# Linear attention in a long kernel: keys pipelined over groups with their sums in strips of the array, queries with one narrow reciprocal a group

## The chip, the cores and the metric

The kernel runs as one program on one core of a Trainium2 chip. The metric is the device time of one execution in microseconds (us); below it is better. Three runs of the kernel before took 4917.1 us in the median (4913.69 to 4922.7).

## The reference, cut to what matters

The program computes two layers of a small transformer for 4096 tokens of 256 numbers. The change lies in the first part, a linear attention with 16 heads of 16 numbers and 64 random features a head:

```python
xn = layernorm(x)                        # folded in by the kernel's keys stage
q, k, v = split(xn @ w_qkv.T, 3)         # heads of 16
q_f = elu(einsum('bhnd,hdf->bhnf', q, proj)) + 1.0
k_f = elu(einsum('bhnd,hdf->bhnf', k, proj)) + 1.0
kv = einsum('bhnf,bhnd->bhfd', k_f, v)
attn = einsum('bhnf,bhfd->bhnd', q_f, kv)
z = 1.0 / (einsum('bhnf,bhf->bhn', q_f, k_f.sum(axis=2)) + 1e-8)
x = layernorm(xn + (attn * z) @ w_out.T + b_out) * gamma + beta
```

`elu(t) + 1` is computed as max(t, 0) + exp(-relu(-t)). Everything is f32. What follows (experts, feed forward, latent attention, two layers of windowed attention) isn't touched.

## The kernel before

The tokens are worked in NG = 8 groups of 512 (SUB = 4 tiles of 128). The program is a row of stages with a barrier between them. Each stage writes out, for each engine by hand, the order of its instructions, and every step waits on semaphores that count finished steps of other engines. SyncE issues all loads and stores of a stage in one order. An f32 matmul is executed as two instructions, each with its own weight load.

**Keys** (`linear_attention_keys`). For each group: VectorE takes statistics (L211, L215), GpSimd the reciprocal root (L198, L200), VectorE normalises into `xn` (L221), TensorE transposes (L302), ScalarE copies to `xnT` (L258), both are stored for the next stages; TensorE makes k (L309), ScalarE copies it (L263). Then for each of the 4 tiles: v (L314), and features by two matmuls of 512 columns (L322) whose weights are k and whose moving operand is `projbd`, a block-diagonal copy of the projections with 32 nonzero rows for each 128 columns. ScalarE makes -relu(-t) (L269) and its exponential (L272), VectorE joins them to `kf` (L237). The sums over tokens are 8 matmuls a tile (L287): weights `kf` of a pair of heads, 128 columns, moving operand `v1`, 34 columns: the pair's v and a one for each head, so the counts come with the sums. The loop over groups is a hardware loop of two groups; a group's statistics, transposes and k come when the one before is through.

**Queries** (`linear_attention_queries`). A group is two quads of 4 pairs of heads. TensorE makes q (L620), and per quad features (L633: 4 matmuls of 32 rows and 512 columns, one for each row strip of the array), denominators `dp` (L645) and numerators `np_` (L650), 4 matmuls each of 128 rows and 32 weight columns, one for each column strip. `count` repeats a head's counts 16 times, so `dp` has the denominator on each of the 128 rows and 512 columns. ScalarE copies it (L596), VectorE inverts all of it (L500) and multiplies (L505), TensorE applies w_out (L662), VectorE adds the residual (L515) and normalises, GpSimd scales with gamma and beta (L465, L470). SyncE's order is the store of y of group g-2 (L424), then the loads of `xnT` and `xn` of group g+2 (L409, L412).

## Time and profile before

| | us |
|---|---|
| three runs, median | 4917.1 |
| profiled execution | 4892.4 |
| its span | 4890.7 |
| keys stage, 17.4 to 269.8 | 252.4 |
| queries stage, 269.8 to 503.5 | 233.7 |

Mean duration of one instruction (ns) in the two stages, from the groups of instructions by line:

| engine | keys | queries |
|---|---|---|
| ScalarE | relu 598, exp 621, xnT copy of 256 columns 385, kT copy 597 | relu 603, exp 644, qT copy 600, den 687 |
| VectorE | kf 686, v copy of 256 columns 422, statistics 4 x (412 + 158), normalisation 4 x 411 | qf 683, attT 692, r 686, statistics 4 x (414 + 157), normalisation 4 x 409 |
| GpSimd | 201 + 1014 | 2347, 2365, 2346, and 203 + 1018 |

VectorE's and GpSimd's instructions are pipelined: busy time over count is some 5% below the mean (64 qf are 40.9 us busy).

How to read the rows further down. In the tables by window the columns are the window and its length in us, then for each engine the busy time and in brackets the number of its instructions: PE (TensorE matmuls), PEld (TensorE weight loads), DVE (VectorE), ACT (ScalarE), POOL (GpSimd); then the granted clock of TensorE (1.00 is 2.4 GHz, 0.50 is 1.2 GHz, between them a mean), the share of the DMA engines, and GB/s. In the order of time a row merges neighbours of one line: start, the time they cover, engine, line, names, shape, count, and in brackets how long the engine had been idle and for whom. In a matmul's shape 32*128 is rows x weight columns, and 32x512 the moving operand. The end of a matmul row holds about 0.2 us until the result stands, so spacings are read from starts.

### The profile page before, as it was taken

What the parts mean: (1) busy time and instruction counts of PE and PEld (TensorE: products, weight loads), DVE (VectorE), ACT (ScalarE), POOL (GpSimd) and SP (SyncE); (2) the same over time, 40 slices, a digit from 0 to 9 for tenths busy, and PEclk for the clock granted to TensorE, in tenths of its full rate; (3) what the DMA queues carried; (4) which work ended last, traced back from release to release, by engine and by line L of the source; (5) the groups of instructions that cost most, each with busy time, mean ns of one, the idle gap of its engine ahead of it and who ended that gap; (6) DMA issues with size and microseconds to landing.
All of it is one profiled execution on the core that took longest, in us unless ns stands there. A gap on an engine that the chain in (4) does not pass through costs nothing. (4 is left out here: it accounts for less than half of the span.)

```text
span 4890.7 us, 92857 instructions
## 1 busy us (share of the span) xinstructions
PE 4313.6 (88%) x33986; PEld 2679.3 (55%) x33986; DVE 2434.9 (50%) x6853; ACT 2702.5 (55%) x4720; POOL 2428.0 (50%) x2035
## 2 busy tenths in 40 slices
PE   7965798978599999999999999977999797999799
PEld 4532344643166666666666666654666454666455
DVE  2346453336344444444444444306898333888532
ACT  3443001217288888888888888834777212777411
POOL 0013000336099999989999999952222221222232
PEclk8888899989599999999999999979999899999899
DMA  1111212227402222222211222032110211111211
GB/s 61 51 56 48 69 40 66 69 77 272 46 8 26 26 29 28 24 24 24 24 24 24 24 24 24 2 115 89 39 37 27 64 52 53 36 40 33 71 52 48
DMA packets 293819, 237.73 MB, mean 49 GB/s; under 512 B 105720, under 2 KB 277528, under 8 KB 290072
## 3 DMA queue, kind: packets, MB, share of 16 engines
q1 hardware_dynamic: 293400, 232.22, 20.0%
q8 instruction: 254, 4.16, 0.4%
q14 instruction: 165, 1.35, 0.1%
HBM read 155.07 MB, written 76.68 MB: 47 GB/s over the span
## 5 line engine op out<-in xcount | busy, mean ns | idle before, releaser
L1834 POOL TENSOR_TENSOR mla_low<-mla_prob 128x896 bf16<-128x896 f32 (+2 forms) x1152 | 1700.2, 1505 | 214.4 <-ACT mla_prob L1940 191.8
L1940 ACT ACTIVATE mla_prob<-mla_scores 128x1024 f32<-128x1024 f32 (+2 forms) x1152 | 1095.0, 956 | 271.1 <-PE mla_scores L2011 214.0
L1851 DVE CUSTOM_DVE_ANT_0 mla_larger<-mla_mx,mla_above 128x512 f32<-128x512 f32 (+1 forms) x1152 | 718.4, 632 | 869.8 <-PE mla_mx L1974 785.9
L2033 PE MATMUL mla_op<-mla_vs,mla_prob 128*128 128x49 bf16 x7104 | 661.4, 187 | 46.6 <-DMA mla_kd<-kd_d 26.2
L1930 ACT ACTIVATE mla_above<-mla_md 128x512 f32<-128x512 f32 x1024 | 610.8, 597 | 152.9 <-PE mla_md L1964 64.3
L2011 PE MATMUL mla_scores<-mla_qs,mla_ks 99*128 99x512 bf16 (+3 forms) x2304 | 680.5, 370 | 6.0 <-ACT mla_prob L1940 6.0
L2035 PE MATMUL mla_op<-mla_vs,mla_low 128*128 128x49 bf16 x7104 | 650.8, 185 | 0.0
L2033 PEld LDWEIGHTS mla_op<-mla_vs,mla_prob 128*128 128x128 bf16 x7104 | 542.8, 98 | 155.5 <-DMA mla_kd<-kd_d 34.8
L2035 PEld LDWEIGHTS mla_op<-mla_vs,mla_low 128*128 128x128 bf16 x7104 | 473.8, 98 | 200.4 <-issue 6.9
L2362 POOL TENSOR_TENSOR win_rn<-win_ssm,win_half 128x16 f32<-128x16 f32 x64 | 186.4, 2913 | 677.5 <-DVE win_ssm L2388 677.5
L1974 PE MATMUL mla_mx<-mla_ks,mla_qs 96*128 96x512 bf16 (+1 forms) x1152 | 411.6, 376 | 61.9 <-DVE mla_mpart L1860 35.6
L1958 PE MATMUL mla_md<-mla_kd,mla_qs 96*128 96x512 bf16 (+1 forms) x1152 | 418.3, 375 | 37.5 <-DMA mla_kd<-kd_d 36.3
L2030 PE MATMUL mla_op<-mla_vf,mla_prob 128*128 128x17 f32 x2688 | 447.7, 268 | 0.0
L2030 PEld LDWEIGHTS mla_op<-mla_vf,mla_prob 128*128 128x128 f32 x2688 | 379.9, 196 | 0.0
L2587 PE MATMUL win_qkv<-win_wqkv,win_hT 128*128 128x512 f32 x768 | 371.4, 607 | 6.4 <-ACT win_hT L2501 3.6
L2539 ACT ACTIVATE win_prob<-win_sc,win_bias,win_rq 128x256 f32<-128x256 f32 x512 | 282.1, 565 | 32.7 <-DVE win_bias L2452 32.7
L1974 PEld LDWEIGHTS mla_mx<-mla_ks,mla_qs 96*128 96x128 bf16 x1152 | 109.7, 98 | 316.7 <-DVE mla_mpart L1851 151.0
L2011 PEld LDWEIGHTS mla_scores<-mla_qs,mla_ks 99*128 99x128 bf16 x2304 | 233.4, 127 | 30.3 <-ACT mla_prob L1940 9.4
L828 PE MATMUL moe_ep<-moe_we,moe_xnT 128*128 128x512 f32 x512 | 233.3, 609 | 9.8 <-DVE moe_acc L800 9.8
L2443 DVE CUSTOM_DVE_ANT_0 win_sc<-win_sc,win_mask 128x256 f32<-128x256 f32 x512 | 201.7, 457 | 34.9 <-PE win_sc L2643 34.9
L2877 DVE SCALAR_TENSOR_TENSOR ff_hid<-ff_up,ff_b1c,ff_gate 128x512 f32<-128x512 f32 x96 | 71.9, 749 | 293.9 <-PE ff_up L2959 260.8
L2547 ACT ACTIVATE win_probT<-win_sc 128x512 f32<-128x512 f32 x256 | 146.8, 599 | 116.7 <-PE win_sc L2654 116.7
(282 smaller groups left out, 7114.0 us busy)
## 6 DMA issues: line engine op xcount, KB each, us to landing
mla_qs<-qk_d SPq DMA_DIRECT2D x96, 128.0 KB, 7.4
mla_ks<-qk_d SPq DMA_DIRECT2D x96, 128.0 KB, 7.2
win_tab<-in_tables SPq DMA_DIRECT2D x64, 128.0 KB, 2.2
mid_d<-win_y SPq DMA_DIRECT2D x64, 128.0 KB, 1.7
ff_h<-mid_d SPq DMA_DIRECT2D x32, 256.0 KB, 4.2
ff_x<-mid_d SPq DMA_DIRECT2D x16, 512.0 KB, 5.4
v_d<-latent_vpart SPq DMA_DIRECT2D x8, 784.0 KB, 5.0
mla_vs<-v_d SPq DMA_DIRECT2D x16, 392.0 KB, 11.8
```

Of the source, the lines that this page charges most:

```text
L1834: nc.gpsimd.tensor_tensor(low[:, n % RING, 0:w], x, high(x), ALU.subtract).then_inc(low_done, 1)
L1851: last = nc.vector.tensor_tensor_reduce(larger[:, at:at + w], mx[:, at:at + w], above[:, k % 2, at:at + w], 1.0, -3e38, ALU.add, ALU.max, ...
L1930: nc.scalar.activation(above[:, k % 2, :], md[:, :], ACT.Relu).then_inc(above_done, 1)
L1940: nc.scalar.activation(prob[:, n % RING, 0:width(n)], score_banks[n % 2][:, 0:width(n)], ACT.Exp, scale=float(HD1) ** -0.5).then_inc(p_don ...
L1958: last = nc.tensor.matmul(md[:, at:at + w], qs[0:DEPTH, h % 2, P * i:P * i + P], kd[0:DEPTH, h % 2, HALF_GROUP * g:HALF_GROUP * g + w], st ...
L1974: last = nc.tensor.matmul(mx[:, at:at + w], qs[0:DEPTH, h % 2, P * i:P * i + P], keys, start=True, stop=True)
L2011: last = nc.tensor.matmul(score_banks[n % 2][:, col:col + w], ks[0:FULL, h % 2, P * k:P * k + P], qs[0:FULL, h % 2, GROUP * c + q0:GROUP * ...
L2030: last = nc.tensor.matmul(o[:, 0:VW], prob[:, n % RING, col + x:col + x + P], vf[:, h % 2, k, :], start=False, stop=False, skip_group_chec ...
L2033: nc.tensor.matmul(o, high(prob[:, n % RING, col + x:col + x + P]), vs[:, h % 2, k, :], start=n == first_of[c] and j == 0 and x == 0, stop ...
L2035: last = nc.tensor.matmul(o, low[:, n % RING, col + x:col + x + P], vs[:, h % 2, k, :], start=False, stop=n == last_of[c] and j == 1, skip ...
L2539: nc.scalar.activation(prob[:, g, k, :], sc[:, 2 * g + e, 2 * P * j:2 * P * j + 2 * P], ACT.Exp, bias=bias[:, g, k:k + 1], scale=rq[:, t % ...
L2587: last = nc.tensor.matmul(qkv[:, b, :], hT[:, c, :], wqkv[:, c, INNER * b:INNER * b + INNER], start=c == 0, stop=c == DC - 1)
```

## The change

In keys the hardware loop becomes iterations written out, in which each engine works on different groups at once. `kT`, `xnT`, `kf` and `v` are double-buffered over groups or halves, and `fp` is one buffer of four banks. A half is 2 tiles. Features of a half are 16 matmuls of 32 rows and 128 columns, one in each of four row strips at a time. The sums are turned round: `v` (32 columns, a pair of heads) and a block of ones are the weights, `kf` is moving with 128 and 256 columns, and the results lie in column strips of `kv`; they are transposed at the end of the stage. x(0) is loaded ahead of the weights. In queries, `dp` holds each denominator once or twice, on 128 rows (4 tiles, 32 rows each) and 128 columns (`count_up`), `invert` works on these 128 columns, `spread_shares` brings the inverses by matmuls with a selecting matrix (`pick`) to the 128 rows and 512 columns of the numerators, and ScalarE copies them (`share`). The load of `xnT` is issued ahead of the store of y, in SyncE's order, and that store comes an iteration later; the bias, w_out, gamma and beta have a semaphore of their own, on which only GpSimd and the first output wait.

```diff
 def linear_attention_keys(nc, x, w_qkvT, projbd, kvbd, ident, xn_d, xnT_d):
...
+        kT = f.sb("kT", [P, 2, DC, GROUP])
+        below = f.sb("below", [P, 4, 512])
+        ez = f.sb("ez", [P, 4, 512])
+        kf = f.sb("kf", [P, 2, 4, 2, DC, P])
...
+        tr = f.psum("tr", [P, 512])
+        kp = f.psum("kp", [P, 512])
+        vp = f.psum("vp", [P, 512])
+        fp = f.psum("fp", [P, 4, 512])
         kv = f.psum("kv", [P, 512])
...
+            sp.dma_start(xin[:, 0, :, :], xg[0]).then_inc(loaded[0], 16)
             sp.dma_start(wkv[:, :, :], rows(w_qkvT[:, D:3 * D])).then_inc(weights, 16)
-            sp.dma_start(xin[:, 0, :, :], xg[0]).then_inc(loaded[0], 16)
+            sp.dma_start(xin[:, 1, :, :], xg[1]).then_inc(loaded[1], 16)
+            for g in range(NG):
+                u = g % 2
+                sp.wait_ge(xn_done, SUB * g + SUB)
+                if g + 2 < NG:
+                    sp.dma_start(xin[:, u, :, :], xg[g + 2]).then_inc(loaded[u], 16)
+                sp.dma_start(xng[g], xn[:, u, :, :]).then_inc(xn_stored[u], 16)
+                sp.wait_ge(xnT_done, 2 * g + 2)
+                sp.dma_start(xnTg[g], xnT[:, u, :, :]).then_inc(xnT_stored[u], 16)
...
+            for g in range(NG + 5):
+                take_v(g - 4, 1)
+                features(g - 4, 1, (0, 1, 2, 3))
+                normalize(g - 1)
+                features(g - 3, 0, (0,))
+                take_v(g - 3, 0)
+                features(g - 3, 0, (1, 2, 3))
+                statistics(g)
...
+            for g in range(NG + 2):
+                negative(g - 2, 0, 0)
+                negative(g - 2, 0, 1)
+                exponent(g - 2, 0, 0)
+                negative(g - 2, 0, 2)
+                exponent(g - 2, 0, 1)
+                negative(g - 2, 0, 3)
+                exponent(g - 2, 0, 2)
+                exponent(g - 2, 0, 3)
+                take_k(g - 1, 0)
+                negative(g - 2, 1, 0)
+                negative(g - 2, 1, 1)
+                exponent(g - 2, 1, 0)
+                negative(g - 2, 1, 2)
+                exponent(g - 2, 1, 1)
+                exponent(g - 2, 1, 2)
+                take_x(g, 0)
+                negative(g - 2, 1, 3)
+                exponent(g - 2, 1, 3)
+                take_k(g - 1, 1)
+                take_x(g, 1)
...
+                for s in range(2):
+                    for c in range(DC):
+                        for r in range(4):
+                            side = slice(SIDE * r, SIDE * r + SIDE)
+                            at = P * (DC * s + c)
+                            last = nc.tensor.matmul(fp[:, r, at:at + P], kT[side, g % 2, c, P * (2 * p + s):P * (2 * p + s) + P],
+                                                    projbd[side, c, P * r:P * r + P], start=True, stop=True, skip_group_check=True)
+                            if s == 1 and c == DC - 1:
...
+                for s in range(2):
+                    for c in range(DC):
+                        for r in range(4):
+                            side = slice(SIDE * r, SIDE * r + SIDE)
+                            pair = 4 * c + r
+                            nc.tensor.matmul(kv[side, P * c:P * c + P], v[:, p, s, SIDE * pair:SIDE * pair + SIDE], kf[:, p, r, s, c, :],
+                                             start=False, stop=True, skip_group_check=True)
+                    for r in range(4):
+                        side = slice(SIDE * r, SIDE * r + SIDE)
+                        last = nc.tensor.matmul(kv[side, 2 * P:4 * P], ones[:, :], kf[:, p, r, s, :, :].rearrange("p c n -> p (c n)"),
+                                                start=False, stop=True, skip_group_check=True)
+                last.then_inc(sums_done, 1)
+
+            for g in range(NG + 3):
+                if g == 1:
+                    pe.wait_ge(weights, 16)
+                add_up(g - 3, 0)
+                project_k(g - 1, 0)
+                add_up(g - 3, 1)
+                raise_features(g - 2, 1)
+                project_v(g - 2, 1)
+                turn(g, 0)
+                project_k(g - 1, 1)
+                project_v(g - 1, 0)
+                turn(g, 1)
+                raise_features(g - 1, 0)
...
+            pe.wait_ge(total_done, 1)
+            for c in range(4):
+                last = nc.tensor.transpose(tr[:, P * c:P * c + P], total[:, P * c:P * c + P], ident[:, :])
...
 def linear_attention_queries(nc, w_qkvT, w_outT, b_out, gamma, beta, projbd, kvbd, ident, xn_d, xnT_d, y_d):
...
-        qf = f.sb("qf", [P, 2, 4, GROUP])
-        den = f.sb("den", [P, 2, GROUP])
-        rec = f.sb("rec", [P, 2, GROUP])
+        qf = f.sb("qf", [P, 2, PAIRS, GROUP])
+        den = f.sb("den", [P, P])
+        rec = f.sb("rec", [P, P])
+        share = f.sb("share", [P, DC, GROUP])
...
+            load_turned(0)
+            load_turned(1)
+            sp.dma_start(bo[:, :], spread(b_out)).then_inc(late_weights, 16)
+            sp.dma_start(wo[:, :, :], rows(w_outT)).then_inc(late_weights, 16)
             load(0)
-            sp.dma_start(bo[:, :], spread(b_out)).then_inc(weights, 16)
-            sp.dma_start(wo[:, :, :], rows(w_outT)).then_inc(weights, 16)
             load(1)
...
             for g in range(NG + 3):
-                if live(g - 2):
-                    sp.wait_ge(y_done, g - 1)
-                    sp.dma_start(yg[g - 2], y[:, g % 2, :, :]).then_inc(stored[g % 2], 16)
-                if live(g + 2):
-                    load(g + 2)
+                load_turned(g + 2)
+                if g >= 2:
+                    load(g)
+                if live(g - 3):
+                    sp.wait_ge(y_done, g - 2)
+                    sp.dma_start(yg[g - 3], y[:, (g - 3) % 2, :, :]).then_inc(stored[(g - 3) % 2], 16)
...
                 norm(g - 2)
-                scale(g - 2)
+                scale(g - 3)
...
+            nc.vector.tensor_copy(pick[:, :, :, :], ident[:, :].rearrange("p (s c) -> p s c", s=SUB)[:, :, 0:H0].unsqueeze(3)
+                                  .broadcast_to([P, SUB, H0, HD0])).then_inc(spread_out, 1)
+            dve.wait_ge(prepared, 3)
+            for copy in range(2):
+                diagonal = count[:, H0 * copy:H0 * copy + PAIRS * (2 * H0 + 2)].rearrange("p (c w) -> p c w", c=PAIRS)
...
+                for r in range(4):
+                    dve.wait_ge(ez_done, 4 * i + r + 1)
+                    nc.vector.scalar_tensor_tensor(qf[:, g % 2, 4 * m + r, :], fp[:, r, :], 0.0, ez[:, r, :],
+                                                   ALU.max, ALU.add).then_inc(qf_done, 1)
...
+                dve.wait_ge(dp_done, g + 1)
+                if g:
+                    dve.wait_ge(rec_done, g)
+                nc.vector.tensor_scalar_add(den[:, :], dp[:, 0:P], 1e-8).then_inc(den_done, 1)
+                dve.wait_ge(den_done, g + 1)
+                if g:
+                    dve.wait_ge(spread_done, 2 * g)
+                nc.vector.reciprocal(rec[:, :], den[:, :]).then_inc(rec_done, 1)
...
+                nc.vector.tensor_tensor(attT[:, g % 2, m, :], np_[:, :], share[:, m, :], ALU.mult).then_inc(att_done, 1)
...
             for g in range(NG + 3):
-                i = 2 * g
-                features(i, 0)
-                features(i, 1)
-                divide(i - 1)
-                features(i, 2)
-                features(i, 3)
+                add(g - 2, 0)
+                features(2 * g)
+                divide(g - 1, 0)
+                add(g - 2, 1)
                 statistics(g - 2)
-                i = 2 * g + 1
-                features(i, 0)
-                features(i, 1)
-                divide(i - 1)
-                add(g - 1, 0)
-                features(i, 2)
-                features(i, 3)
+                divide(g - 1, 1)
+                features(2 * g + 1)
                 normalize(g - 2)
-                add(g - 1, 1)
+                invert(g)
...
+            def take_share(g, m):
+                if not live(g):
+                    return
+                act.wait_ge(spread_done, 2 * g + m + 1)
+                if g:
+                    act.wait_ge(att_done, 2 * (g - 1) + m + 1)
+                nc.scalar.activation(share[:, m, :], dp[:, :], ACT.Copy).then_inc(share_done, 1)
+
+            for g in range(NG + 2):
+                take(g, 0)
+                exponents(2 * g)
+                take_share(g - 1, 0)
+                take(g, 1)
+                take_share(g - 1, 1)
+                exponents(2 * g + 1)

...
             def project(g, m):
                 if not live(g):
...
+                    pe.wait_ge(share_done, 2 * g)
+                for c in range(PAIRS):
+                    for s in range(SUB):
+                        side = slice(2 * H0 * s, 2 * H0 * s + 2 * H0)
+                        last = nc.tensor.matmul(dp[side, 0:P], count[:, 2 * H0 * c:2 * H0 * c + 2 * H0], qf[:, g % 2, c, P * s:P * s + P],
+                                                start=c == 0, stop=c == PAIRS - 1, skip_group_check=True)
+                last.then_inc(dp_done, 1)
...
+                for s in range(SUB):
+                    last = nc.tensor.matmul(dp[:, P * s:P * s + P], pick[:, s, H0 // 2 * m:H0 // 2 * m + H0 // 2, :].rearrange("p h d -> p (h d)"),
+                                            rec[:, :], start=True, stop=True, skip_group_check=True)
+                last.then_inc(spread_done, 1)
...
-            for g in range(NG + 2):
-                raise_features(2 * g, 0)
-                raise_features(2 * g, 1)
-                attend(2 * g - 1)
-                project(g + 1, 0)
-                raise_features(2 * g + 1, 0)
-                raise_features(2 * g + 1, 1)
-                attend(2 * g)
-                output(g - 1, 0)
-                project(g + 1, 1)
-                output(g - 1, 1)
+            for g in range(NG + 3):
+                project(g, 0)
+                output(g - 2, 0)
+                attend(g - 1, 0)
+                raise_features(2 * g)
+                count_up(g - 1)
+                project(g, 1)
+                spread_shares(g - 1, 0)
+                output(g - 2, 1)
+                spread_shares(g - 1, 1)
+                raise_features(2 * g + 1)
```

## Rows read from the trace of the kernel before

**Rows 1.** Busy time of each engine by stage: keys, then queries.
```profile
17.40:269.80 252.40, 220.20 (x898) 141.29 (x898) 79.66 (x195) 98.49 (x180) 10.60 (x20) 0.83 0.17 54
269.80:503.50 233.70, 134.36 (x576) 53.04 (x576) 137.70 (x210) 85.03 (x160) 66.11 (x43) 0.80 0.19 58
```

**Rows 2.** Order of time in keys: start us, us, engine, line, operation [idle before].
```profile
22.68 1.41 DVE L211 BATCH_NORM_STATS2 keys_stats<-keys_xin 128x6 f32<-128x256 f32 x4 [4.73 <-DMA keys_xin<-in_L_attn_x]
...
235.72 1.40 DVE L211 BATCH_NORM_STATS2 keys_stats<-keys_xin 128x6 f32<-128x256 f32 x4
...
242.34 3.78 PE L309 MATMUL keys_kp<-keys_xnT,keys_wkv 128*128 128x512 f32 x4 [0.47 <-ACT keys_xnT L258]
```

**Rows 3.** Order of time in keys, TensorE in one tile of 128 tokens.
```profile
227.08 1.88 PE L322 MATMUL keys_fp<-layer_projbd,keys_kT 128*128 128x512 f32 x4
...
228.79 1.87 PE L287 MATMUL keys_kv<-keys_v,keys_kf 128*128 128x34 f32 x16
...
230.50 1.11 PE L314 MATMUL keys_vp<-keys_wkv,keys_xnT 128*128 128x256 f32 x4
...
231.44 1.88 PE L322 MATMUL keys_tr<-layer_projbd,keys_kT 128*128 128x512 f32 x4
```

**Rows 4.** Order of time in the last stages: matmuls of 128 columns, undivided and in strips.
```profile
4022.23 0.60 PE L2943 MATMUL ff_tr<-keep_ident,ff_zb 128*128 128x128 f32 x4
4022.67 0.59 PE L2967 MATMUL ff_up<-ff_zT,ff_w1e 128*128 128x512 f32 x1
...
4144.90 1.09 PE L2654 MATMUL win_sc<-keep_ident,win_share 128*128 128x128 f32 x8 [0.86 <-DVE win_share L2466]
...
4149.79 1.09 PE L2666 MATMUL win_sc<-win_probT,win_v 128*64 128x128 f32 x16 [0.47 <-ACT win_probT L2547]
```

**Rows 5.** Order of time in queries, a store of y to the next one.
```profile
350.54 0.39 SPq L424 DMA_DIRECT2D y_d<-queries_y  x1
...
357.57 3.78 PE L620 MATMUL queries_qp<-queries_xnT,queries_wq 128*128 128x512 f32 x4 [9.39 <-DMA queries_xn<-xn_d]
...
378.07 0.39 SPq L424 DMA_DIRECT2D y_d<-queries_y  x1
```

**Rows 6.** Groups of VectorE instructions in queries: busy us, mean ns, idle before.
```profile
L500 DVE RECIPROCAL queries_rec<-queries_den 128x512 f32<-128x512 f32 x16 | 53.6, 3347 | 9.6 <-ACT queries_den L596 9.6
L491 DVE SCALAR_TENSOR_TENSOR queries_qf<-queries_fp,queries_ez 128x512 f32<-128x512 f32 x64 | 40.9, 683 | 68.8 <-ACT queries_ez L588 68.8
```

**Rows 7.** Order of time in queries: four row strips, then four column strips.
```profile
345.18 1.14 PE L633 MATMUL queries_fp<-queries_qT,layer_projbd 32*128 32x512 f32 x8
...
346.25 1.06 PE L645 MATMUL queries_dp<-queries_qf,queries_count 128*32 128x512 f32 x8
...
347.14 1.04 PE L650 MATMUL queries_np<-queries_qf,queries_weigh 128*32 128x512 f32 x8
```

**Rows 8.** Order of time in queries: ScalarE's two functions of a feature bank.
```profile
376.45 1.09 ACT L582 ACTIVATE queries_below<-queries_fp 128x512 f32<-128x512 f32 x2
...
377.41 1.17 ACT L588 ACTIVATE queries_ez<-queries_below 128x512 f32<-128x512 f32 x2
```

**Rows 9.** Order of time: queries' start and last store; then one issue, us to landing.
```profile
283.35 3.78 PE L620 MATMUL queries_qp<-queries_xnT,queries_wq 128*128 128x512 f32 x4 [15.62 <-DMA queries_bt<-in_L_attn_beta]
...
499.52 0.37 SPq L424 DMA_DIRECT2D y_d<-queries_y  x1
...
queries_xnT<-xnT_d SPq DMA_DIRECT2D x8, 512.0 KB, 4.9
```

**Rows 10.** Busy time in the stretch with the most matmuls per us of a long run.
```profile
1572.65:1590.83 18.18, 17.65 (x258) 12.56 (x257) 9.12 (x31) 15.86 (x24) 17.04 (x13) 1.00 0.58 71
```

**Rows 11.** Busy time and granted clock: within keys, queries' matmuls, queries' wait.
```profile
60.00:80.00 20.00, 19.31 (x81) 11.71 (x80) 5.47 (x10) 9.31 (x17) 0.00 (x0) 0.94 0.15 44
343.00:348.20 5.20, 4.89 (x32) 2.17 (x32) 3.45 (x9) 2.25 (x5) 2.41 (x2) 1.00 0.02 3
348.20:357.50 9.30, 0.00 (x0) 0.00 (x0) 7.91 (x14) 2.85 (x6) 5.30 (x4) 0.73 0.53 170
```

More of the change, by code:

```diff
@@ new lines, in exponent @@
+            def exponent(g, p, r):
+                if not live(g):
+                    return
+                n = 4 * (2 * g + p) + r
+                act.wait_ge(below_done, n + 1)
+                if n >= 4:
+                    act.wait_ge(kf_done, n - 3)
+                nc.scalar.activation(ez[:, r, :], below[:, r, :], ACT.Exp, scale=-1.0).then_inc(ez_done, 1)
+            for g in range(NG + 2):
[19 more added lines that the diff above has]
+                take_x(g, 1)
@@ new lines, in _, with turn @@
+            nc.tensor.matmul(kv[:, :], ident[:, :], zeros[:, :], start=True, stop=True)
+            def turn(g, h):
+                if not live(g):
+                    return
+                pe.wait_ge(xn_done, SUB * g + 2 * h + 2)
+                if 2 * g + h:
+                    pe.wait_ge(xnT_done, 2 * g + h)
+                for s in range(2):
+                    for c in range(DC):
+                        last = nc.tensor.transpose(tr[:, P * (DC * s + c):P * (DC * s + c) + P], xn[:, g % 2, 2 * h + s, P * c:P * c + P], ident[:, :])
+                last.then_inc(tr_done, 1)
@@ new lines, in add_up @@
+            def add_up(g, p):
+                if not live(g):
+                    return
+                pe.wait_ge(v_done, 2 * g + p + 1)
+                pe.wait_ge(kf_done, 4 * (2 * g + p) + 4)
+                for s in range(2):
+                    for c in range(DC):
+                        for r in range(4):
[8 more added lines that the diff above has]
+                last.then_inc(sums_done, 1)
@@ L643, in attend @@
+            def attend(g, m):
+                if not live(g):
+                    return
+                pe.wait_ge(qf_done, 8 * g + 4 * m + 4)
+                if 2 * g + m:
+                    pe.wait_ge(att_done, 2 * g + m)
                 for j in range(4):
                     side = slice(ROWS_OF_PAIR * j, ROWS_OF_PAIR * j + ROWS_OF_PAIR)
-                    last = nc.tensor.matmul(dp[side, :], count[:, 4 * m + j, :, :].rearrange("p h d -> p (h d)"), qf[:, i % 2, j, :],
-                                            start=True, stop=True, skip_group_check=True)
```

407 lines of the change are left out of this document (198 added, 209 removed).

## The prediction

> **What bounds the kernel now.** I read the stretches by stage first [rows 1]: the two stages that change take 252.4 us (keys) and 233.7 us (queries) of a span of 4890.7 us. Everything before and after them is untouched, so only these 486.1 us can move. The profiled execution took 4892.4 us, 1.7 us more than its span and 24.7 us below the median of 4917.1 us; savings are worked out in its time and taken off the median.
>
> In keys TensorE is the busiest engine (220.2 of 252.4 us), VectorE and ScalarE are under 40%. The statistics of group 0 and of group 7 start 213.0 us apart [rows 2], so a group takes 30.4 us. Starts of consecutive TensorE rows give the price of an instruction at full clock [rows 3] (every f32 matmul stands as two instructions): 512 columns 0.43 us (1.71 for 4), 256 columns 0.22 (0.94 for 4), and 34 columns still 0.11 (1.71 for 16), which the weight loads set. 128 columns take 0.11 (0.44 for 4) [rows 4]. A group costs: transposes 16 x 0.11 = 1.8; k 8 x 0.43 = 3.4; v 16 x 0.216 = 3.5; features 16 x 0.43 = 6.9; sums 64 x 0.11 = 7.0; together 22.6 us. The other 7.8 us are waits, since a group is done from end to end before the next begins, and time at the lower clock (mean 0.83 [rows 1]; the row of k at 242.34 has 3.78 us for 4 instructions, near twice 1.7 [rows 2]).
>
> In queries no engine is over 59%. Two stores of y are 27.5 us apart, which is a group [rows 5]. TensorE waits 9.4 us for a load that SyncE issued only behind the store of y [rows 5], and VectorE has 53.6 us in 16 reciprocals of 3.35 us [rows 6], 6.7 us a group.
>
> **Keys after.** The features become 32 matmuls a group of 32 rows and 128 columns, 64 instructions, which lie in four row strips of the array; the sums become 32 of 32 weight columns x 128 columns, and 16 of x 256, in four column strips. Do four strips run side by side when the matmul is only 128 columns long? Queries shows four strips of 512 columns: 8 instructions in 1.07 us by rows, 8 by columns in 0.89 [rows 7], that is 2 x 0.43. For 128 columns the nearest rows are of the last stages [rows 4]: 16 instructions in two column strips take 1.09 us, and 8 undivided ones take 1.09 as well. So two strips of 128 columns run side by side at 0.11 a round; four aren't shown. Bounds: 0.11 a round of four, or, with no overlap, 0.11 an instruction (its price is in rival B). I take the first, as four strips of 512 and two of 128 both behave so.
>
> TensorE by group then: transposes 1.8, k 3.4, v 3.5, features 16 rounds x 0.11 = 1.8, sums 16 x 0.11 + 8 x 0.216 = 3.5; together 14.0 (22.6 before). The array changes its division six times a group; 1.07 against 0.86 in the row of features puts one at 0.2 us [rows 7], so 1.2: 15.2 us.
>
> What could be later than TensorE? The four feature banks are single. From the end of a raise: ScalarE makes 4 negatives and 4 exponentials, 1.09 and 1.17 us for two [rows 8], so 4.5; then 0.3 for semaphores, VectorE's last feature at 0.65 (40.9/64 [rows 6]), 0.1, and the next raise 0.2 + 0.9: 6.7 us. TensorE's own work between and with these raises is 5.2 + 0.8 + 0.9 = 6.9 in one half, and 7.4 + 0.9 = 8.3 in the other, where the bank's loop is 7.3 (one xnT copy of 0.6, table, stands within it). So TensorE stays the bound, by 0.2 and 1.0 us. ScalarE needs 2 x 4.5 + 4 x 0.6 = 11.4, VectorE 8 x 0.65 + 2 x 0.69 + 3.2 = 9.8 (table). The waits in front of add_up (v and kf of two iterations ago) and of turn are met earlier; SyncE's loads go out two groups ahead. I take 15.8, with 0.6 for jitter.
>
> Ends: x(0) is issued before the weights, so statistics start some 2.3 us earlier than 22.68 (two 512 KB loads took 5.2 together) [rows 2], the first transposes near 24.3. Eleven iterations. To fill: 3 (transposes), 10 (k, the first features, partly at the lower level), 15 (a half of features, 6.9 with ScalarE as the bound, then 8.2 of TensorE). Full: 5 x 15.8 = 79. To drain: 14 without transposes, 14.6 for the last half's bank loop, features and sums, 3.5 for the copy of the sums, four transposes and four copies out. That is 139. Stage: 6.9 + 139 + 1.5 (end of block) = 147.4, against 252.4: **-105 us**.
>
> **Queries after.** The reciprocal becomes 128 columns: 3.35/4 = 0.84 (a fixed part would make it 1.0; bound 0.84 to 1.2), and an addition of about 0.25; 6.7 becomes 1.1 a group. Two `den` activations give way to two `share` copies, same size, 0.69 or 0.60. TensorE: project 3.4, output 3.5, features and attend 4 rounds x 0.43 each = 3.4, count_up 16 rounds of four x 0.11 = 1.8 (as the removed dp, 1.7), spread 16 x 0.11 = 1.8 (new); together 13.9, and seven changes of division 1.4: 15.3 us. From the table, VectorE: features 5.2, attT and r 4 x 0.69, statistics and normalisation 3.2, reciprocal 1.1: 12.3. ScalarE 9.0 + 4 x 0.65 = 11.6. GpSimd 3 x 2.35 + 1.2 = 8.3.
>
> The chain over a turn, from the end of raise(2g+1) at 0: features complete at 5.6 (as above); TensorE does attend, project, output, attend and is at raise(2g+2) at 6.0; count_up ends 8.9; VectorE inverts until 10.4 under project, which ends at 10.8; spread 11.7; ScalarE copies share by 12.5 under output, which ends 13.4; spread 14.3; features(2g+2), queued behind invert and add, are complete at 13.7; raise(2g+3) ends 15.4. Everything is covered, but by 0.3 to 0.6 us in three places; without that cover a group gets up to 1 us longer. The load of xnT is issued after project(g,1), some 19 us before project(g+2,0) needs it, against 4.9 us to landing [rows 9], and y(g-3) is stored before SyncE has to issue the next one, so the 9.4 us wait goes. On GpSimd scale(g-3) now stands behind norm(g-2), which waits for the statistics of g-2; y leaves a group later, which costs nothing but in the tail, as y has two buffers and 8.3 us of work lie in 15.8. What is late next is TensorE itself. I take 15.8.
>
> Ends: TensorE started 13.5 us into the stage, behind beta [rows 9]. Now it needs wq (256 KB) and xnT (512 KB), 5 us by the load just named; the copies into pick and count lie under it. Then 14 (cold start, two halves of features), 7 x 15.8 = 110.6, 13.4 (last count, spread, attend), 5.5 (last output), and 14.4 for add, statistics, scale and store (4.0 from the last store's issue to the next stage [rows 9]). Together 162.9 against 233.7: **-71 us**. The later bias, gamma and beta loads are hidden: the first output comes over 30 us in.
>
> Sum: -176 us. 4917.1 - 176 = **4741 us**; in the time of the profiled execution 4716.
>
> **The two rules of the skill that I weighed.** The dispatch of TensorE: the densest long stretch has 258 matmuls in 18.18 us [rows 10], 70 ns each, and its own work may have set that. The Trainium skill (TensorE: Matmul & The Clock Gate, Part 1, "Wait — 56ns, not 53.3ns?") says that in one setting the sequencer spends about 62 ns on every matmul, and that this binds where the array work is shorter. By it keys has 200 x 62 ns = 12.4 us a group, under 15.2, but the dense run of 132 matmuls (sums, k, sums, features) would take 8.2 instead of 6.9; the sum would be 4752. That a faster array moves the limit to the readers of PSUM is said in the Trainium skill (TensorEngine Tiling (Array Packing), Performance Considerations, PSUM Bottleneck); by it the bank's loops of 6.7 and 7.3 would be the period, 14.0, and the result the same, as TensorE's 15.2 is above it.
>
> **Rivals.**
> A: the clock. Its mean was 0.83 and 0.80 in these stages, 0.94 in a keys stretch with few waits, 1.00 while queries' matmuls ran and 0.73 over a wait with none [rows 1, 11]. Waits are what I see it fall after, and these go; but the strips use a quarter of the array each. If the mean stays at 0.83, TensorE's 8 x (14.0 + 13.9) = 223 us grow by 46: 4787.
> B: dispatch. At 70 ns a matmul [rows 10] the dense 132 take 9.3 instead of 6.9, and count_up's 64 take 4.5 instead of 1.8: 8 x (2.4 + 2.7) = 41 us: 4782. No overlap of four strips in 128 columns would cost more: features +5.3, sums +10.4, count +5.3 a group, 168 us: 4909. Against it stand the two-strip rows.
> C: a fixed order of four engines with covers of 0.2 to 0.6 us slips: 1.7 us more a group, 27 us: 4768.
> D, slower: the strips don't hold the higher level, and TensorE runs these stages at 1.2 GHz. Adding 223 x (1/c - 1) = 176 gives the point from which it decides, a mean clock c of 0.56. At 0.50 it costs 223: 4964. For it speaks that the lower level stood at 242.34, 6 us after sums of 34 columns [rows 2]; against it the 1.00 in queries' strips [rows 11].
> E: the stages don't overlap as written (a wait met in the wrong iteration), and only the load and reciprocal are saved, 8 x 11 us in queries: 4830.
>
> **Chances.** Forecast 0.60; A 0.16; B 0.07; C 0.12; D 0.02; E 0.03. The range: 4710, where the jitter (16 x 0.6) and 21 us of the fills and ends are not there, to 4810, which takes in A, B and C and some of their sums. Under 0.2%, some 10 us, a difference can't be told here. Faster 0.96, within 0.01, slower 0.03.
>
> **What would show it.** Statistics of consecutive keys groups 15 to 16.5 us apart, and stores of y likewise; 32-row features of 128 columns with 32 instructions in about 1.1 us; sums of 48 matmuls in 1.8; TensorE over 90% busy in both stages at a mean clock above 0.93; no wait for xnT. Wrong it would be if the stage of keys took over 170 us or queries over 185, if TensorE waited mainly for ScalarE's exponentials, or if the clock stayed near 0.8.

## The result, and the profile after

| | before | after |
|---|---|---|
| median (4 runs each) | 4915.4 us (4907.52 to 4922.7) | 4742.7 us (4734.84 to 4744.72) |
| profiled execution | 4892.4 us, span 4890.7 | 4734.8 us, span 4733.1 |

The ratio of the medians is 0.9644, 95% interval 0.9626 to 0.9662. The medians lie 172.7 us apart; the forecast was 176 us and 4741 us. The sum was hit closer than its parts, and by luck, as two misses of opposite sign cancel; so the parts are what is worth reading.

The busy time of each engine by stage in the kernel after: keys, queries, and the untouched stage experts behind them. Columns: stretch, length, then busy time and instructions of PE, PEld, DVE, ACT and POOL, granted clock, DMA share, GB/s. The first two answer to [rows 1].
```profile
17.90:155.20 137.30, 120.93 (x1542) 82.54 (x1542) 75.98 (x183) 85.10 (x161) 10.34 (x21) 0.99 0.30 97
155.20:326.40 171.20, 129.67 (x1088) 74.42 (x1088) 110.14 (x212) 83.59 (x160) 66.34 (x42) 0.90 0.25 80
326.40:645.90 319.50, 284.99 (x736) 131.81 (x736) 150.20 (x424) 4.70 (x8) 0.14 (x2) 0.90 0.15 49
```
Keys went from 252.4 to 137.3 us (-115.1, forecast -105), queries from 233.7 to 171.2 (-62.5, forecast -71). Together that is -177.6, forecast -176: two misses of opposite sign. The third line is a surprise: experts, of which no instruction changed, took 319.5 us and 301.8 before, 17.7 us more. All other stages moved by 2 us or less. So the two profiled executions differ by 157.6 us and the medians by 172.7.

One group of keys in full, in order of time on TensorE, answers to [rows 3] (L358 is k, L398 and L402 the sums, L383 the features, L368 v, L348 the transposes):
```profile
70.22 1.98 PE L358 MATMUL keys_kp<-keys_xnT,keys_wkv 128*128 128x512 f32 x4
72.13 0.64 PE L398 MATMUL keys_kv<-keys_kf,keys_v 128*32 128x128 f32 x16
72.59 0.61 PE L402 MATMUL keys_kv<-keys_kf,keys_ones 128*32 128x256 f32 x8
73.02 0.62 PE L398 MATMUL keys_kv<-keys_kf,keys_v 128*32 128x128 f32 x16
73.46 0.61 PE L402 MATMUL keys_kv<-keys_kf,keys_ones 128*32 128x256 f32 x8
74.00 1.17 PE L383 MATMUL keys_fp<-layer_projbd,keys_kT 32*128 32x128 f32 x32
75.11 1.99 PE L368 MATMUL keys_vp<-keys_wkv,keys_xnT 128*128 128x256 f32 x8
76.94 0.60 PE L348 MATMUL keys_tr<-keep_ident,keys_xn 128*128 128x128 f32 x4
77.38 1.88 PE L358 MATMUL keys_kp<-keys_xnT,keys_wkv 128*128 128x512 f32 x4
79.09 1.89 PE L368 MATMUL keys_vp<-keys_wkv,keys_xnT 128*128 128x256 f32 x8
80.82 0.60 PE L348 MATMUL keys_tr<-keep_ident,keys_xn 128*128 128x128 f32 x4
81.35 1.17 PE L383 MATMUL keys_fp<-layer_projbd,keys_kT 32*128 32x128 f32 x32
82.45 0.64 PE L398 MATMUL keys_kv<-keys_kf,keys_v 128*32 128x128 f32 x16
...
84.33 0.70 PE L358 MATMUL keys_kp<-keys_xnT,keys_wkv 128*128 128x512 f32 x1
```
Read the first column: no row has an idle time in brackets, and 84.33 - 70.22 = 14.11 us is the period. It was 14.11 or 14.12 us five times running, and TensorE's busy time over these five groups is the whole of it:
```profile
48.96:119.52 70.56, 70.56 (x963) 49.16 (x962) 44.40 (x103) 51.62 (x101) 4.83 (x8) 1.00 0.31 99
```
TensorE is the bound, and no other wait is left.

### The profile page after: what moved, and what is told of

The parts are those of the page before. It is cut to its first block and busy times, and to the rows that moved or that the text cites. A ratio compares the mean times of both kernels' runs of the same rounds, so it can differ in the third digit from the quotient of the medians.

```text
span 4733.1 us, 94828 instructions
## 1 busy us (share of the span) xinstructions
PE 4223.2 (89%) x35142; PEld 2644.1 (56%) x35142; DVE 2403.0 (51%) x6842; ACT 2687.7 (57%) x4701; POOL 2428.2 (51%) x2035
## 5 line engine op out<-in xcount | busy, mean ns | idle before, releaser
L2104 PE MATMUL mla_md<-mla_kd,mla_qs 96*128 96x512 bf16 (+1 forms) x1152 | 418.7, 375 | 37.4 <-DMA mla_kd<-kd_d 36.3
L2685 ACT ACTIVATE win_prob<-win_sc,win_bias,win_rq 128x256 f32<-128x256 f32 x512 | 281.9, 563 | 32.7 <-DVE win_bias L2598 32.7
L974 PE MATMUL moe_ep<-moe_we,moe_xnT 128*128 128x512 f32 x512 | 249.4, 644 | 9.8 <-DVE moe_acc L946 9.8
```

Of the source, the lines that this page charges most:

```text
L2104: last = nc.tensor.matmul(md[:, at:at + w], qs[0:DEPTH, h % 2, P * i:P * i + P], kd[0:DEPTH, h % 2, HALF_GROUP * g:HALF_GROUP * g + w], st ...
L2685: nc.scalar.activation(prob[:, g, k, :], sc[:, 2 * g + e, 2 * P * j:2 * P * j + 2 * P], ACT.Exp, bias=bias[:, g, k:k + 1], scale=rq[:, t % ...
```

## The experiments

All stage lengths below are from traces, one execution of each kernel, in us:

| kernel | keys | queries | experts |
|---|---|---|---|
| before | 252.4 | 233.7 | 301.8 |
| after | 137.3 | 171.2 | 319.5 |
| before_again | 252.9 | 234.0 | 303.6 |
| after_again | 138.2 | 171.8 | 303.4 |
| keys_only | 138.0 | 234.9 | 317.4 |
| queries_only | 254.8 | 171.6 | 324.9 |
| keys_whole_features | 171.3 | 172.5 | 315.0 |
| queries_old_loads_ahead | 254.8 | 205.9 | 304.9 |
| queries_old_narrow | 255.9 | 205.6 | 303.8 |
| queries_old_both | 252.6 | 176.5 | 323.4 |
| queries_scale_early | 139.0 | 156.0 | 312.4 |
| queries_scale_and_load_early | 138.9 | 155.5 | 303.7 |
| experts_bias_early | 139.0 | 170.8 | 285.1 |

### Each half alone, and both kernels once more

```diff
 # keys_only: the kernel before, with
-def linear_attention_keys(...)      # of before
+def linear_attention_keys(...)      # of after
 # queries_only: the kernel before, with
-def linear_attention_queries(...)   # of before
+def linear_attention_queries(...)   # of after
 # before_again, after_again: no edit
```


> Keys stage new, queries stage old. Theory 1 (the two stages add): the keys stage takes 137 us as in the changed kernel, queries 234 us as before, the median is 115 us below before, near 4800. Rival (the new keys help or harm the stage behind it): the sum of this saving and that of the queries alone differs from 172 us by more than 8. On the experts stage behind them, which in the changed kernel took 319.5 us against 301.8: theory L says its length depends on how its group falls against the granted clock, so it may be near 302 or near 320 in any kernel; rival Q says the new queries stage brings it about, so here it is 302.

> Keys stage old, queries stage new. Theory 1: queries takes 171 us, keys 252 us, the median is 58 to 63 us below before, near 4855. Theory L: the experts stage 302 or 320 us, by chance. Rival Q: 320 us here, as in the changed kernel.

> The kernel before once more, for a second trace. Theory L: the experts stage takes 302 us again or about 320 us; 320 us would explain why this kernel's untraced runs lie 15 to 30 us above its traced one (4892). Rival Q: 302 us.

> The changed kernel once more, for a second trace. Keys 137 us and queries 171 us to within 2 us. Theory L: experts 302 to 320 us, not tied to the first trace's 319.5. Rival Q: 319.5 again.

Measured: keys_only 4807.9 us (ratio 0.9782, 0.9744 to 0.982), queries_only 4846.0 us (0.9859, 0.9819 to 0.9899), against 4911.2 us of the kernel before in the same runs; before_again 4889.2 and after_again 4722.5 us, one execution each. The savings add: 103.3 + 65.2 = 168.5, beside 172.7 for both, 4 us from it where the rival wanted more than 8. By stage it is cleaner still: each new half takes the same alone as together, within 1 us. The median of keys_only missed its expectation: 103.3 us in place of 115, though its stage gave 114.4. The stages outside the change scatter by more than that. The saving of queries_only, 65.2 us, is just above the 58 to 63 expected.

These runs also bear on experts. The starts of its groups are 34.6, 36.3 or 37.5 us apart, in every kernel. In before they are 38.1, 36.3, 34.6, 34.6, 36.3, 34.6, 34.6; in after 38.4, 36.3, and then 37.5 to the end; in after_again, the same program, 38.2, 36.3, 34.6, 34.6, 36.3, 34.6, 34.6. keys_only, with the old queries, ends in 37.6 too. So the longer experts is no effect that the change has each time: it comes and goes between executions of one program. Whether the change makes it more frequent isn't shown, as before was traced twice and was short both times. The stage longest outside the change, latent attention, also scatters (2020.7 to 2038.1 us over these traces), and why is open. Open too is why both traced executions of before, 4892.4 and 4889.2 us, lie 10 us or more below every untraced one beside them; experts was no longer in these traces than 303.6 us.

### Do four strips really run side by side?

```diff
...
-for r in range(4):
-    nc.tensor.matmul(fp[:, r, at:at + P], kT[side, ...], projbd[side, c, P * r:P * r + P], ...)
+nc.tensor.matmul(fp[:, DC * s + c, :], kT[:, g % 2, c, ...], projbd[:, c, :], ...)
...
```
The layout of `kf` and the indices of the sums over it are turned to match.

> The kernel after, but keys computes its features with undivided matmuls of 128 rows and 512 columns (4 a half of a group in place of 16 strips of 32 rows and 128 columns); order, waits and buffers stay. Theory S (TensorE's own work sets the period of keys, and four strips of 128 columns truly run side by side): a half of the features takes 3.43 us instead of 1.17, less up to two changes of division of 0.1 to 0.2 us, so a group takes 14.1 + 4.1 to 4.5 = 18.2 to 18.6 us, eight groups 33 to 36 us: the stage goes from 137.3 to 170 to 173 us. Rival R (the period is set by the loop of the feature banks through ScalarE and VectorE, and TensorE merely fills it): the longer raise is partly covered, a group takes 14.1 to 16 us and the stage 137 to 152 us.

TensorE in one group of keys_whole_features, in order of time (L380 is the features, L348 the transposes):
```profile
73.02 3.60 PE L380 MATMUL keys_fp<-layer_projbd,keys_kT 128*128 128x512 f32 x8
76.54 0.65 PE L393 MATMUL keys_kv<-keys_kf,keys_v 128*32 128x128 f32 x16
...
82.21 3.70 PE L380 MATMUL keys_fp<-layer_projbd,keys_kT 128*128 128x512 f32 x8
85.74 1.89 PE L368 MATMUL keys_vp<-keys_wkv,keys_xnT 128*128 128x256 f32 x8
```
A half of the features takes 3.52 us from start to start in place of 1.11 (74.00 to 75.11 above), the period went from 14.11 to 18.78 us, and the stage to 171.3. That is theory S. Its 18.2 to 18.6 us was a little low: the two halves add 2 x 2.4 = 4.8 us, and the changes of division that go give back only 0.2. Nothing of the 2.4 us a half was covered. So four strips of 32 rows and 128 columns run side by side here, and all of TensorE's work in keys counts.

### What each edit gives the old queries

```diff
 # queries_old_loads_ahead
+if live(g + 2): load(g + 2)
 if live(g - 2): ... sp.dma_start(yg[g - 2], ...)
-if live(g + 2): load(g + 2)
 # queries_old_narrow
-nc.vector.reciprocal(rec[:, i % 2, :], den[:, i % 2, :])
+nc.vector.reciprocal(rec[:, i % 2, 0:P], den[:, i % 2, 0:P])
 # queries_old_both: the two together
```


> The kernel before, but SyncE issues the two loads for g+2 ahead of the store of y(g-2); nothing else. Theory (waits add up in series): TensorE's wait of 9.4 us for the load goes, partly replaced by the next wait, 5 to 9.4 us a group and 40 to 70 us of the 233.7 us of queries: 164 to 194 us. Rival (the chain through den, the reciprocal of 512 columns and attT is as long as the load's path): 0 to 3 us a group, the stage stays at 210 to 234 us.

> The kernel before, but the reciprocal in queries covers only 128 of its 512 columns; the other columns are left out and hold a constant, so the outputs are not the reference's. Theory: VectorE gets back 2 x 2.5 us a group, but TensorE's wait for the load that is issued behind the store of y remains: 1 to 4 us a group, the stage goes from 233.7 to 202 to 226 us. Rival (the reciprocal sets the period): 5 us a group, 194 us.

> The kernel before, with the loads of g+2 ahead of the store of y(g-2) and the reciprocal over 128 of 512 columns (the rest left out, outputs not the reference's); the order of the four engines stays as before. Theory (the two price edits are the whole gain of queries): the stage comes to 165 to 175 us, as the 171.2 us of the new stage. Rival (the new order of the engines, sums a group at a time, gives a share of its own): 180 to 200 us, the rest down to 171 is the order's.

The last three distances between starts of groups are 27.2 to 27.4 us before, 20.2 to 21.4 with the loads ahead, 23.9 to 24.1 with the narrow reciprocal, and 17.0 with both; the stages took 205.9, 205.6 and 176.5 us. The narrow reciprocal alone fell into its theory's range. The loads ahead fell between their theory (up to 194) and their rival (from 210), and the two together lie 1.5 us above their theory's 175, nearer to it than to the rival's 180. The groups of VectorE's reciprocals with the loads ahead and with both edits:
```profile
L500 DVE RECIPROCAL queries_rec<-queries_den 128x512 f32<-128x512 f32 x16 | 53.6, 3349 | 15.0 <-ACT queries_den L596 15.0
```
```profile
L502 DVE RECIPROCAL queries_rec<-queries_den 128x128 f32<-128x128 f32 x16 | 15.2, 948 | 8.2 <-ACT queries_den L598 8.2
```
TensorE's longest waits between 329 and 413 us (in total, times, longest one), first with the loads ahead, then with the narrow reciprocal, then with both:
```profile
PE queries_fp L633 <- DVE queries_qf L491: 14.5, 4, 3.9
```
```profile
PE queries_qp L622 <- DMA queries_xn<-xn_d: 27.3, 3, 9.3
```
```profile
PE queries_fp L635 <- DVE queries_qf L492: 7.4, 6, 1.7
```
The gains are 27.8, 28.1 and 57.2 us: they add, so the load and the reciprocal lay one behind the other in the chain of a group. With the loads ahead, the wait of 9.4 us for the load is gone, and one of up to 3.9 us for VectorE's features, queued behind the reciprocal of 3.35 us, takes a part of its place. With the narrow reciprocal alone the wait for the load stays at 9.3. The old order with both edits and 16 narrow reciprocals is only 5 us longer than the new stage, and its first product still starts 14.4 us in, against 4.6 us in the new one. Without the 9.8 us of this head start it would be, by this estimate, at 166.7 us, ahead of the new order's 171.2, although its period is longer: something in the new order costs more than its shorter period gives. The next runs look for it.

### The new queries' lost microseconds

Four groups of instructions in queries of the kernel after, L667 being the normalisation:
```profile
L667 DVE TENSOR_SCALAR queries_yh<-queries_r,queries_mv,queries_rstd 128x256 f32<-128x256 f32 x32 | 25.4, 852 | 12.2 <-POOL queries_ys L575 12.2
...
L554 POOL TENSOR_TENSOR queries_xb<-queries_xn,queries_bo 128x1024 f32<-128x1024 f32 x8 | 18.9, 2368 | 80.7 <-DMA queries_xn<-xn_d 54.5 <-DVE queries_r L641 13.2 <-DMA queries_bt<-in_L_attn_beta 13.0
L783 PE MATMUL queries_dp<-queries_rec,queries_pick 128*128 128x128 f32 x128 | 17.4, 279 | 5.3 <-DVE queries_rec L622 4.6 <-ACT queries_share L724 0.7
L622 DVE RECIPROCAL queries_rec<-queries_den 128x128 f32<-128x128 f32 x8 | 7.6, 953 | 0.3
```
The same in order of time, one group:
```profile
235.59 2.38 POOL L575 TENSOR_TENSOR queries_ys<-queries_yh,queries_gm 128x1024 f32<-128x1024 f32 x1
...
238.05 2.38 POOL L580 TENSOR_TENSOR queries_y<-queries_ys,queries_bt 128x1024 f32<-128x1024 f32 x1
238.11 3.44 DVE L667 TENSOR_SCALAR queries_yh<-queries_r,queries_mv,queries_rstd 128x256 f32<-128x256 f32 x4 [0.86 <-POOL queries_ys L575]
...
238.93 1.96 PE L771 MATMUL queries_dp<-queries_qf,queries_count 128*32 128x128 f32 x64
...
240.81 1.98 PE L747 MATMUL queries_qp<-queries_xnT,queries_wq 128*128 128x512 f32 x4
...
241.47 0.27 DVE L618 TENSOR_SCALAR queries_den<-queries_dp 128x128 f32<-128x128 f32 x1
...
242.78 0.49 PE L783 MATMUL queries_dp<-queries_rec,queries_pick 128*128 128x128 f32 x2
```
And the durations of L667's instructions taken singly (shortest, median, longest, ns), in the first group of tokens and in the one above:
```profile
L667 DVE TENSOR_SCALAR queries_yh<-queries_r,queries_mv,queries_rstd x4: 405/406/407, 205.9 to 206.9; 128x256 f32<-128x256 f32 x4
...
L667 DVE TENSOR_SCALAR queries_yh<-queries_r,queries_mv,queries_rstd x4: 402/402/2470, 238.1 to 241.1; 128x256 f32<-128x256 f32 x4
```
The mean of 852 ns hides that three of four take 402 ns and the first takes 2470. It is so in seven of the eight groups (2429 to 2482 ns), each time 60 ns into GpSimd's second operation. In the first group, where GpSimd has nothing to scale yet, all four take some 406 ns. The normalisation of g-2 waits until GpSimd's first operation of scale(g-3) has read yh; GpSimd goes straight on to its second, 60 ns before VectorE starts, and VectorE's first instruction ends just after GpSimd's (238.11 + 2.47 = 240.58, and 238.05 + 2.38 = 240.43). The distance of the two ends is 0.15 us each of the seven times. GpSimd is not slowed: both of its operations take 2.36 us in the mean. VectorE is not slowed by GpSimd in general either: 20 of its features and 8 of its statistics in this stage start inside an operation of GpSimd, and take 0.68 to 0.69 and 0.41 us as elsewhere. The reciprocal, queued behind the normalisation, starts some 2 us late. Of the seven distances between starts of groups, the three over 15.1 us are those into which a slow start falls. The Trainium skill (SBUF — State Buffer, "SBUF: two separate sides") says that VectorE in a two-port mode and GpSimd share one pair of ports, that whichever starts first holds it for its whole instruction, and that the other blocks. The 2470 ns beside 2.38 us, and the common end, agree with it. That the pair is the cause is its statement; the trace shows only the timing.

```diff
 for g in range(NG + 3):      # GpSimd
     add_bias(g)
     norm(g - 2)
-    scale(g - 3)
+    scale(g - 2)             # queries_scale_early
 for g in range(NG + 3):      # SyncE, in queries_scale_and_load_early too
+    if g >= 1: load(g + 1)
     load_turned(g + 2)
-    if g >= 2: load(g)
```


> The kernel after, but GpSimd in queries runs scale(g-2) behind norm(g-2), as the kernel before did, in place of scale(g-3). Theory P (two engines in each other's way): the normalisation of VectorE (852 ns for 256 columns, 409 before the change) no longer runs beside GpSimd's two tensor operations and comes back to 0.41 to 0.5 us each; its wait for GpSimd goes, the reciprocal starts earlier and TensorE's waits for the spread and the drain shrink: 4 to 8 us in the drain and 0.2 to 0.9 us a group, the stage goes from 171.2 to 156 to 166 us. Rival T (TensorE's own 15 us a group set the stage): normalisation gets shorter, but the stage stays within 169 to 172 us.

> As the run before, and SyncE issues load(g+1) of xn ahead of load_turned(g+2), so that GpSimd's bias addition, which waited for this load four times (54.5 us in all), finds it landed. Theory P2: norm no longer stands behind a late bias addition; another 0 to 4 us go from the stage (152 to 166 us). Rival T: no difference to the run before, within 1 us.

Normalisation in queries_scale_early: its group, and one group of tokens in order of time:
```profile
L667 DVE TENSOR_SCALAR queries_yh<-queries_r,queries_mv,queries_rstd 128x256 f32<-128x256 f32 x32 | 11.0, 410 | 3.4 <-issue 3.4
```
```profile
238.67 1.38 DVE L667 TENSOR_SCALAR queries_yh<-queries_r,queries_mv,queries_rstd 128x256 f32<-128x256 f32 x4 [0.24 <-issue]
240.13 2.38 POOL L575 TENSOR_TENSOR queries_ys<-queries_yh,queries_gm 128x1024 f32<-128x1024 f32 x1 [1.55 <-DVE queries_yh L667]
```
No instruction of the normalisation is slow any more (404 to 415 ns). The stage took 156.0 us, 15.2 less, at the strong end of theory P. The starts of groups, irregular before (15.1, 15.1, 16.2, 15.3, 16.1), became 15.08 or 15.09 five times out of five after the second; that gives 1.1 + 0.3 + 1.0 us, of which a slower start takes 0.7 back. The end of the stage, from the start of the last group's first product, went from 61.5 to 47.9 us, which is the larger part, 13.6 us; the theory had 4 to 8. There scale(g-2) no longer stands behind the statistics of the next group. So the edit removes two things, the slow starts and the late scale, and no run parts them. Four slow starts of some 2.05 us lie in this end, so by estimate at most 8.2 of the 13.6 us are theirs, and 5.4 or more are the late scale's. GpSimd's waits for the xn load (45.7 us still, in this run) cost nothing: with the load early too they are gone and the stage is 155.5, within the 1 us of rival T; theory P2's 0 to 4 us hold 0.5 as well, so this run decides nothing but that the wait was cheap.

Their single executions took 4717.4 and 4710.4 us, with experts at 312.4 and 303.7, so of these times only the stages are to be compared.

### Why experts has three lengths

Experts in the kernel after, in order of time between the first and the second tile of a group, then the granted clock of this stretch and of the next:
```profile
423.69 0.60 PE L981 MATMUL moe_mp<-keep_ident,moe_mask 128*8 128x128 f32 x4
...
424.96 1.13 PE L985 MATMUL moe_bp<-moe_be,moe_maskT 8*128 8x256 f32 x4 [0.68 <-ACT moe_maskT L953]
...
427.31 1.22 PE L974 MATMUL moe_ep<-moe_we,moe_xnT 128*128 128x512 f32 x1 [1.22 <-DVE moe_acc L946]
```
```profile
423.00:427.30 4.30, 2.42 (x10) 1.03 (x9) 1.40 (x4) 0.59 (x1) 0.00 (x0) 0.89 0.00 0
427.30:433.40 6.10, 6.09 (x8) 2.59 (x9) 4.19 (x9) 0.00 (x0) 0.00 (x0) 0.52 0.00 0
```
TensorE waits 0.68 us for ScalarE's copy of the mask and 1.22 for VectorE to free a bank, which itself waited for the bias product. Then it works without a gap, but at 0.52, mostly the lower of the two levels (1.2 GHz), for some 6 us. These waits are the same in groups of all three lengths; the granted clock is not. Here are a group of 36.3 and one of 37.5 us in this kernel, and one of 34.6 in after_again:
```profile
378.70:415.00 36.30, 34.40 (x93) 15.88 (x92) 18.83 (x53) 0.59 (x1) 0.00 (x0) 0.95 0.14 44
415.00:452.60 37.60, 35.71 (x95) 16.41 (x93) 18.77 (x53) 0.59 (x1) 0.00 (x0) 0.91 0.13 42
```
```profile
416.20:450.80 34.60, 32.70 (x93) 15.29 (x92) 18.77 (x53) 0.59 (x1) 0.00 (x0) 1.00 0.14 45
```

```diff
 for b in range(4):
     ...                                   # product b of the tile
+    if s == 0 and b == 1: ...             # wait for the mask, transpose it
+    if s == 0 and b == 2: ...             # wait for its copy, the two bias products
-if s == 0: ...                            # both, behind the fourth product
```


> The kernel after, but in experts TensorE transposes the mask behind the second of the four products of the first tile, and makes the two bias products behind the third, in place of both behind the fourth. Theory I (the idle 0.7 and 1.2 us around the bias products are what the lower level of TensorE's clock follows): both waits go, a group takes 34.6 - 1.9 = 32.7 us and never 36.3 or 37.5; the stage goes from 301.8 to 319.5 us to 284 to 290 us, and the scatter between executions shrinks by its 18 us. Rival W (the lower level has another cause): a group takes 32.7 at best but still 34.4 to 35.6 in some or all, and the stage 290 to 305 us.

TensorE in experts_bias_early in order of time, and the same kernel's windows over one group:
```profile
449.31 0.60 PE L981 MATMUL moe_mp<-keep_ident,moe_mask 128*8 128x128 f32 x4
449.75 1.88 PE L974 MATMUL moe_ep<-moe_we,moe_xnT 128*128 128x512 f32 x4
451.56 1.13 PE L986 MATMUL moe_bp<-moe_be,moe_maskT 8*128 8x256 f32 x4
452.62 3.70 PE L974 MATMUL moe_ep<-moe_we,moe_xnT 128*128 128x512 f32 x8
```
```profile
420.00:452.60 32.60, 32.60 (x93) 15.22 (x92) 18.79 (x54) 0.59 (x1) 0.00 (x0) 1.00 0.15 48
```
Both waits are gone, the clock is 1.00, and the six last distances of groups are 32.59 us each, against 32.7 expected. The stage is 285.1 us; theory I holds. Each earlier length explains itself: 34.6 is 32.6 plus the waits of 1.9 us at a clock of 1.00, and 36.3 and 37.5 are 34.6 plus time at the lower level that follows the waits (0.95 and 0.91). Which of the three a group gets, with the same waits, is not explained. The kernel's median is 4711.2 us (4700.6 to 4718.1, ratio to before 0.9602, 0.9579 to 0.9626), 31.5 us under the one of the kernel after, and better than both kernels. The two were measured at different times, and before stood at 4910.6 us beside this one and at 4915.4 beside the other, so some 27 us are the edit's. Joined with the early scale it should be near 4696 us (4711.2 - 15.2) by estimate, if they add as stages did here; that wasn't run.

## Why the prediction held, and where it missed

- **TensorE as the bound of keys, no slip (rival C), no wait for ScalarE**: right. TensorE is 70.56 of 70.56 us busy over five groups. The period was 14.1, not 15.8, and this is where most of the extra 10 us come from (5 full groups x 1.7 = 8.5). The mis-sized terms: the transposes, priced as 16 instructions of 0.11 = 1.8 us a group, stand as one instruction each, 4 in 0.44 us (76.94 to 77.38), so 0.9 us for the 8 transposes of a group. [Rows 4] had the price of an instruction right; their number I had taken from f32 matmuls, which stand as two instructions each. The jitter of 0.6 was nothing: a chain with no idle time on its bound engine has none. The changes of division came to 1.1 in sum, forecast 1.2, though not 0.2 each: 0.2 from k to the sums (70.22 to 72.13 for 1.71 of work), 0.24 in each row of features (1.11 for 8 rounds of 0.109), and 0.1 each in four places: sums to features, transposes to features, sums to k, and the v behind the features.
- **Four strips of 128 columns at 0.11 us a round**: right, as the undivided features show (+2.4 us a half). One round of four takes 0.109 us of start-to-start time.
- **Rival B, dispatch**: fell. Its price of 70 ns was one for each instruction, of which an f32 matmul has two. The dense 132 are sums (82.45 to 84.33), then k, sums and features (as from 70.22 to 75.11, one group earlier): 1.88 + 4.89 = 6.77 us, where 6.9 was forecast and 9.3 was this rival's; count_up's 64 take 240.81 - 238.93 = 1.88 us, 29 ns each, where 1.8 was forecast and 4.5 was the rival's. By the 62 ns of the Trainium skill (TensorE: Matmul & The Clock Gate, Part 1, "Wait — 56ns, not 53.3ns?"), with which the sum would have been 4752, they would take 8.2 and 4.0 us; the measured ones are shorter, so it doesn't bind here.
- **Rivals A and D, the clock**: keys ran at 0.99 (0.83 before), queries at 0.90 (0.80 before), so the strips did not bring the lower level here. A fell in keys; in queries part of the loss remains, in the waits of the end. The second half of queries' loop, and its end:
```profile
217.00:264.60 47.60, 46.08 (x412) 26.64 (x408) 41.33 (x77) 31.34 (x61) 26.04 (x16) 1.00 0.28 90
264.60:326.10 61.50, 31.97 (x268) 20.88 (x264) 36.03 (x70) 14.87 (x29) 31.43 (x20) 0.82 0.15 52
```
- **Rival E**: fell by the stage lengths. Its price of 8 x 11 us for load and reciprocal alone was too high: they gave 57.2 us.
- **Reciprocal 0.84 (0.84 to 1.2)**: measured 0.953, since it shrank from 3.35 us by 3.5 and not by 4. The addition is 0.28 (forecast 0.25).
- **Queries, period and start**: the first product comes at 4.6 us (forecast 5), the first iteration takes 12.6 (14), the period is 14.8 to 16.2 (15.8). Up to the last group's product the stage was 4.1 us ahead of the forecast.
- **Queries, the end**: the step that failed. It was put at 15.8 + 13.4 + 5.5 + 14.4 = 49.1 us and took 61.5. The prediction said that scale(g-3) behind norm(g-2) "costs nothing but in the tail", and then gave the tail nothing for it; and it priced VectorE by durations of before, with normalize beside GpSimd at the 409 ns that it takes alone. With scale early the end is 47.9, so the 49.1 was the price of another order than the one written.
- **The signs it named**: the period of keys is 14.1 us, below its 15 to 16.5; TensorE is busy 88% of keys and 76% of queries, where it said over 90% of both; the clock of queries is 0.90, where it said above 0.93. In queries these misses come mostly of the end: from 217 to 264.6 us TensorE is busy 97% at 1.00. As named came the 32 instructions of features in 1.1 us and the 48 of the sums in 1.9, priced at 1.8.
- **Nothing elsewhere**: right by the medians, but by stages that scatter. In one trace against another, experts alone can hide 18 us.

## What to carry over

When an instruction is moved to another iteration, ask what it waits for in the last iterations too, where nothing covers it, and which engine starts beside it: here VectorE was released by the first of two GpSimd operations exactly into the second. A mean twice its old value in the table of groups is the sign; look at shortest and longest singly. On an engine that is the bound and never idle, the sum of start-to-start prices is the period, with nothing to add for jitter, so every instruction has to be counted right; the end of a pipeline has its own order and wants its own sum.

## What the runs showed of the hardware that was not expected

- A VectorE instruction of 402 ns (256 columns, f32, both operands in SBUF) takes 2429 to 2482 ns when it starts 60 ns after a GpSimd operation of 2.38 us, seven times out of seven, and ends 0.15 us behind it; GpSimd's takes the same time as alone. VectorE's features (which read PSUM) and statistics keep their durations beside GpSimd.
- TensorE's waits of 0.68 and 1.22 us, with 1.1 us of 8-row products between them, are followed in some groups by 6 us at the lower level and in others not, in one and the same program; with the waits removed it was at 1.00 from the second group to the last.
- A transpose of f32 stands as one instruction of 0.11 us per 128 columns, where an f32 matmul of 128 columns stands as two.
